# A GRU kernel on one core: the step loops written out in full

## The chip, the cores and the metric

The kernel runs on one core of a Trainium2 chip. The metric is the device time of one execution in microseconds (us), lower is better. Times are medians over runs; the profile is of one execution.

## What is computed

The input x has 8 sequences of 256 steps and 256 channels. Two residual layers follow each other:

```python
x = x + L0(x, cond, weight)   # modulated linear layer: scale by cond, matmul, normalise
x = x + L1(x, cond, ...)      # GRU over the 256 steps, state H of 8 x 256, H starts as cond

def step(H, xs):              # L1, once for each step, in order
    xz, xr, xh = xs           # X @ Wxz.T + bxz and so on, known ahead for all steps
    Z = sigmoid(xz + H @ Whz.T + bhz)
    R = sigmoid(xr + H @ Whr.T + bhr)
    H_tilda = tanh(xh + R * H @ Whh.T + bhh)
    H_new = Z * H + (1.0 - Z) * H_tilda
    return H_new, H_new @ Whq.T + bhq
```

All data is float32. Only the GRU's steps hang on one another: 256 times a small matmul of 8 columns for each gate, with a sigmoid, a tanh and an update between.

## The kernel before

Channels lie on the partitions (2 chunks of 128, `KC`), the 8 sequences in the free dimension. A prologue of some 34 us loads the weights, computes the first layer in four groups of 64 steps and splits float32 weights and inputs into bfloat16 parts (`w_part`, `x1_rest`, `x1_rest2`), whose products together give the float32 result. GpSimd makes the parts of x at lines 264 to 270 in a loop of its own, one block of 16 steps (`BLOCK`) at a time, 16 blocks.

Then come the steps. Every engine has the same loop of four passes (`ITERS`), and in a pass 64 steps (`BODY`) are written out. A step does this:

- TensorE (L597): 24 products of the reset gate from `hidden` into `chunk_bank` (`gate_products(R, ...)`), 12 of the update gate into `z_rec_bank`, one product of bulk work, in the last 8 steps of a block a bias product (L487), 24 of the candidate from `r_hidden` into `chunk_bank`, and five more of bulk work. All gate products go through the helper `rec` (L535). Bulk work is in the first four steps of a block the output product of the block before (L518, `y_bank`), and in the other twelve the input products of the block after (L526, `z_bank` and `chunk_bank`).
- ScalarE (L292): two sigmoids for R (L298), one for Z (L301), two tanh (L304), and a copy that seeds the next update gate (L286). Its sigmoid and tanh share a function table, which the compiler loads ahead of the first sigmoid of the loop body.
- VectorE (L413): R * H and its parts (L421, L425, L429), the sum of the update gate (L433), the new state by a scan (L448), and its parts and a copy (`split_h`, L322, L326, L328).
- SyncE (L227) stores a finished block of output (L224).

The order of the work is written out by hand. Engines are joined by semaphores that count steps. In a loop the step number is not known when the program is built, since `it` is a register:

```python
with pe.Fori(0, ITERS) as it:
    for s in range(BODY):
        t = it * BODY + s
```

so a wait such as `pe.wait_ge(ready[0], t + 1)` compares with a register, and an address such as `bass.ds((n + 1) * BC, BC)` is computed in registers. A pass ends with an addition and a compare-and-branch on each engine.

Of the kernel before, what the change touches and what calls it, by code (L numbers as in the profile page):

```python
# [5 lines left out]
def modulated_linear_then_gru(  # L6
# [48 lines left out]
    ITERS = T // BODY  # L55
    SLOTS = 2 * BLOCK
    NB = T // BLOCK
# [9 lines left out]
    with ctx:  # L67
# [51 lines left out]
        def high(words):  # L119

            return words.bitcast(bf16).rearrange(
                {2: "p (c two) -> p c two", 3: "p k (c two) -> p k c two",
                 4: "p g k (c two) -> p g k c two"}[len(words.shape)], two=2)[..., 1]
# [80 lines left out]
        @block.sync  # L204
        def _(sp):
            sp.dma_start(cond[:, :, :], cond_cm).then_inc(ld_cond, 16)
            for q in range(2):
                sp.sem_inc(stored[q], 16)
            for k in range(KC):
                sp.sem_inc(g_ready[k], 1)  # L210
            sp.dma_start(x[:, :, 0:GC], x_cm[:, :, 0:GC]).then_inc(ld_x[0], 16)
            sp.dma_start(w_rec[:, :, :, :], w_rec_cm).then_inc(ld_wrec, 16)
            for i in range(1, GROUPS):
                at = slice(i * GC, (i + 1) * GC)
                sp.dma_start(x[:, :, at], x_cm[:, :, at]).then_inc(ld_x[i], 16)
                if i == 1:
                    sp.dma_start(w_out[:, :, :], w_out_cm).then_inc(ld_wout, 16)
                if i == 2:
                    sp.dma_start(w_in[:, :, :, :], w_in_cm).then_inc(ld_win, 16)

            def store(n, parity):

                sp.wait_ge(res_ready, (n + 1) * KC)
                sp.dma_start(out[:, :, bass.ds(n * BC, BC)], result[:, 1 - parity, :, :]  # L224
                             ).then_inc(stored[1 - parity], 16)

            with sp.Fori(0, ITERS) as it:  # L227
                for b in range(BODY // BLOCK):
                    store(it * (BODY // BLOCK) + b, b % 2)
            store(NB, 0)  # L230
            sp.wait_ge(stored[0], 16 + 16 * (NB // 2))
            sp.wait_ge(stored[1], 16 + 16 * (NB // 2 + 1))

        @block.gpsimd
        def _(pool):
            nc.gpsimd.memset(minus_half[:, :, :], -0.5).then_inc(exponent_ready, 1)
            nc.gpsimd.memset(x1[:, :, 0:BC], 0.0)
            nc.gpsimd.memset(hidden[:, :, BLOCK:SLOTS - 1, 2::3], 0.0)
            nc.gpsimd.memset(x1[:, :, (1 + NB) * BC:], 0.0).then_inc(x1_ready, 1)
            pool.wait_ge(exponent_ready, 1)  # L240
            pool.wait_ge(d_sq_ready, 1)
            nc.gpsimd.tensor_tensor(d[:, :, :], d_sq[:, :, :], minus_half[:, :, :], ALU.pow).then_inc(d_ready, 1)

            def split_weight(w, rest, rest2, nth):
                nc.gpsimd.tensor_tensor(rest[...], w[...], high(w[...]), ALU.subtract).then_inc(bulk_rest, 1)
                pool.wait_ge(bulk_rest, nth)
                nc.gpsimd.tensor_tensor(rest2[...], rest[...], high(rest[...]), ALU.subtract).then_inc(bulk_parts, 1)

            for i in range(GROUPS):
                pool.wait_ge(lin_ready, i + 1)  # L250
                for k in range(KC):
                    add = nc.gpsimd.tensor_tensor(
                        x1[:, k, BC + i * GC:BC + (i + 1) * GC],
                        lin[:, k, :, :].rearrange("p t b -> p (t b)")[:, i * GC:(i + 1) * GC],
                        x[:, k, i * GC:(i + 1) * GC], ALU.add)
                add.then_inc(x1_ready, 1)
                if i == 0:
                    pool.wait_ge(ld_wout, 16)
                    split_weight(w_out, w_out_rest, w_out_rest2, 1)
                if i == 2:  # L260
                    pool.wait_ge(ld_win, 16)
                    split_weight(w_in, w_in_rest, w_in_rest2, 2)
            pool.wait_ge(x1_ready, 1 + GROUPS)
            with pool.Fori(0, NB) as n:
                cols = bass.ds((n + 2) * BC, BC)
                nc.gpsimd.tensor_tensor(x1_rest[:, :, cols], x1[:, :, cols], high(x1[:, :, :])[:, :, cols],
                                        ALU.subtract).then_inc(x1_own, 1)
                pool.wait_ge(x1_own, n + 1)
                nc.gpsimd.tensor_tensor(x1_rest2[:, :, cols], x1_rest[:, :, cols], high(x1_rest[:, :, :])[:, :, cols],
                                        ALU.subtract).then_inc(x1_parts, 1)  # L270

        @block.scalar
        def _(act):
            act.dma_start(w_mod[:, :, :], w_mod_cm).then_inc(ld_wmod, 16)
            act.dma_start(bias_rows[:, :, :], gate_bias).then_inc(ld_bias, 16)
            act.dma_start(z_bx_bh[:, :, :], z_bias).then_inc(ld_zbias, 16)
            act.dma_start(bq[:, :], out_bias).then_inc(ld_bq, 16)

            act.wait_ge(ld_wrec, 16)
            nc.scalar.activation(w_part[0][:, :, :, :], w_rec[:, :, :, :], ACT.Copy).then_inc(part_ready, 1)  # L280
            act.wait_ge(rest_ready, 1)
            nc.scalar.activation(w_part[1][:, :, :, :], w_rec_rest[:, :, :, :], ACT.Copy).then_inc(part_ready, 1)

            def seed_z(parity, j):

                nc.scalar.activation(  # L286
                    z_rec_bank[:, 0:KC * Z_GROUPS * B].rearrange("p (m g b) -> p m g b", m=KC, g=Z_GROUPS)[:, :, PARTS, :],
                    z_in[:, parity, :, j, :], ACT.Copy).then_inc(z_seeded, 1)

            act.wait_ge(z_seeded, 1)  # L290

            with act.Fori(0, ITERS) as it:  # L292
                for s in range(BODY):
                    t = it * BODY + s
                    p, j = s // BLOCK % 2, s % BLOCK
                    for k in range(KC):
                        act.wait_ge(pre_r[k], t + 1)
                        nc.scalar.activation(r_gate[k], pre(p, R, k, j, j + 1),  # L298
                                             ACT.Sigmoid).then_inc(r_ready[k], 1)
                    act.wait_ge(pre_z, t + 1)  # L300
                    nc.scalar.activation(scan_mul[:, :, 2::3], z_pre[:, :, :], ACT.Sigmoid, scale=-1.0)  # L301
                    for k in range(KC):
                        act.wait_ge(pre_g[k], t + 1)
                        nc.scalar.activation(hidden[:, k, (s - 1) % SLOTS, 3:3 + PART:3], pre(p, G, k, j, j + 1),  # L304
                                             ACT.Tanh).then_inc(g_ready[k], 1)
                    seed_z((s + 1) // BLOCK % 2, (s + 1) % BLOCK)

        @block.vector
        def _(dve):
# [100 lines left out]
                    out=result[:, 1 - parity, k, :], in0=y_bank[:, k * BC:(k + 1) * BC], scalar=bq[:, k:k + 1],  # L410
                    in1=x1[:, k, bass.ds(n * BC, BC)], op0=ALU.add, op1=ALU.add).then_inc(res_ready, 1)

            with dve.Fori(0, ITERS) as it:  # L413
                for s in range(BODY):
                    t = it * BODY + s
                    p, j = s // BLOCK % 2, s % BLOCK
                    n = it * (BODY // BLOCK) + s // BLOCK
# [40 lines left out]
        def _(pe):  # L458
# [135 lines left out]
                products(1, 0, 1, 2)  # L594
                products(1, 1, 1, 2).then_inc(done[1], 1)

            with pe.Fori(0, ITERS) as it:  # L597
                for s in range(BODY):
                    t = it * BODY + s
                    p, j = s // BLOCK % 2, s % BLOCK  # L600
                    n = it * (BODY // BLOCK) + s // BLOCK
                    before = (s - 1) % SLOTS


                    gate_products(R, t, p, j, lambda k, lo, hi: h_parts(k, before, lo, hi),
                                  h_ready, g_ready[1], h_rest, h_rest2, pre_r)

                    pe.wait_ge(z_seeded, t + 1)
                    for m in range(KC):
                        for k in range(KC):  # L610
                            for wp in range(PARTS):
                                mm = rec(z_rec_bank[:, m * Z_GROUPS * B:(m * Z_GROUPS + PARTS) * B], Z, m, k, wp,
                                         h_parts(k, before, 0, PARTS), m == 0 and k == 0 and wp == 0)
                    mm.then_inc(rec_z, 1)


                    bulk(6 * j, n, p)
                    if j in BIAS_AT:
                        in_bias(1 - p, *BIAS_AT[j])


                    gate_products(G, t, p, j, rh_parts, rh_ready, r_ready[1], rh_rest, rh_rest2, pre_g)


                    for i in range(1, 6):
                        bulk(6 * j + i, n, p)
# [47 lines left out]
```

## Time and profile before

| What | us |
|---|---|
| median of 3 runs | 712.47 |
| lowest and highest run | 712.17, 713.28 |
| span of the profiled execution | 711.9 |
| TensorE matmuls busy | 672.9 (95%) |
| TensorE weight loads busy | 619.7 (87%) |
| VectorE busy | 471.0 (66%) |
| ScalarE busy | 215.8 (30%) |
| GpSimd busy | 43.8 (6%) |

The profile records the span of its execution, from the first to the last instruction, and no other time of it. Busy times of engines overlap. PE is TensorE's matmul row and PEld its weight loads, DVE is VectorE, ACT is ScalarE, POOL is GpSimd, SP is SyncE. Ends of matmuls are modelled, so starts are the better measure. Register, branch and semaphore instructions do not count as busy.

### The profile page before, as it was taken

The page shows a single profiled execution, that of the slowest core. Times are in us where ns is not written, and L with a number is a line of the kernel's source. Part 1 is how long each engine was busy: PE and PEld are TensorE (multiplying, and loading weights), DVE is VectorE, ACT ScalarE, POOL GpSimd, SP SyncE. Part 2 cuts the span into 40 slices and gives each one's busy share as a digit, 9 for nine tenths or more (in the row PEclk, how much of TensorE's full clock was granted, in tenths as well). Part 3 has the DMA queues.
Part 4 walks back from the last instruction along what each step waited for, and adds up shares of the span by engine and source line. Part 5 has one row for each costly group of instructions (what it writes and reads, how often), then busy time and mean ns, then how long its engine had stood idle before and what let it go on. Part 6 is the DMA issues. An engine that isn't in the chain of part 4 may idle for free.

```text
span 711.9 us, 40676 instructions
## 1 busy us (share of the span) xinstructions
PE 672.9 (95%) x17100; PEld 619.7 (87%) x17100; DVE 471.0 (66%) x3690; ACT 215.8 (30%) x1543; POOL 43.8 (6%) x53
## 2 busy tenths in 40 slices
PE   5878999999969999999997999999996999999998
PEld 3467999999969999999986999999995999999997
DVE  4887666666746667676664766667664676767665
ACT  2012333332322333333332333333332333333332
POOL 3784000000000000000000000000000000000000
PEclk9955555555555555555555555555555555555555
DMA  7000000000000000000000000000000000000000
GB/s 247 1 2 11 4 11 5 11 5 4 12 7 11 4 4 12 3 12 4 11 6 5 12 3 12 4 11 5 8 8 6 12 4 11 5 4 12 3 11 11
DMA packets 7034, 9.45 MB, mean 13 GB/s; under 512 B 848, under 2 KB 5200, under 8 KB 6832
## 3 DMA queue, kind: packets, MB, share of 16 engines
q1 hardware_dynamic: 6288, 6.17, 2.6%
q8 instruction: 142, 2.33, 1.3%
q14 instruction: 60, 0.49, 0.2%
q10 hardware_dynamic: 544, 0.46, 0.2%
HBM read 4.40 MB, written 2.23 MB: 9 GB/s over the span
## 4 chain that ended last, share of the span: by engine, by line
PE 90%; DVE 5%; issue 3%; DMA 1%; ACT 1%; DVEq 0%; SPq 0%; ACTq 0%
PE chunk_bank L535 45%; PE z_rec_bank L535 15%; PE chunk_bank L526 12%; PE y_bank L518 9%; PE z_bank L526 6%; DMA x<-x_cm 1%; PE chunk_bank L487 1%; DVE xs L342 1%; DVE hidden L448 1%; PE chunk_bank L462 1%; DVE r_hidden L425 1%; DVE lin L352 0%; PE r_bank L462 0%; DVE bias_rows L383 0%; DVE hidden L322 0%
## 5 line engine op out<-in xcount | busy, mean ns | idle before, releaser
L535 PEld LDWEIGHTS chunk_bank<-hidden,w_part 128*128 128x128 bf16 x6144 | 194.7, 104 | 45.2 <-issue 11.5
L535 PE MATMUL chunk_bank<-hidden,w_part 128*128 128x8 bf16 x6144 | 210.9, 173 | 13.6 <-issue 10.7
L535 PE MATMUL chunk_bank<-r_hidden,w_part 128*128 128x8 bf16 x6144 | 208.7, 169 | 3.4 <-DVE r_hidden L429 2.9
L535 PEld LDWEIGHTS chunk_bank<-r_hidden,w_part 128*128 128x128 bf16 x6144 | 199.8, 106 | 4.3 <-DVE r_hidden L429 3.2
L535 PE MATMUL z_rec_bank<-hidden,w_part 128*128 128x24 bf16 x3072 | 148.9, 201 | 7.1 <-issue 7.1
L448 DVE TENSOR_TENSOR_SCAN hidden<-scan_mul,hidden 128x24 f32<-128x24 f32 x512 | 84.1, 205 | 90.2 <-ACT hidden L304 87.8
L535 PEld LDWEIGHTS z_rec_bank<-hidden,w_part 128*128 128x128 bf16 x3072 | 123.9, 112 | 7.4 <-issue 7.4
L421 DVE TENSOR_TENSOR r_hidden<-r_bank,hidden 128x8 f32<-128x8 f32 x256 | 42.6, 166 | 129.7 <-ACT r_bank L298 129.7
L301 ACT ACTIVATE scan_mul<-z_pre 128x16 f32<-128x16 f32 x256 | 57.3, 224 | 209.1 <-DVE z_pre L433 209.1
L298 ACT ACTIVATE r_bank<-chunk_bank 128x8 f32<-128x8 f32 x256 | 41.5, 162 | 244.3 <-PE chunk_bank L535 244.3
L304 ACT ACTIVATE hidden<-chunk_bank 128x8 f32<-128x8 f32 x512 | 74.2, 183 | 0.6 <-PE chunk_bank L535 0.6
L429 DVE TENSOR_TENSOR r_hidden<-r_hidden 128x8 f32<-128x8 f32 x512 | 73.9, 173 | 0.0
L425 DVE TENSOR_TENSOR r_hidden<-r_hidden 128x8 f32<-128x8 f32 x512 | 73.1, 171 | 0.0
L322 DVE TENSOR_TENSOR hidden<-hidden 128x8 f32<-128x8 f32 x514 | 73.0, 174 | 0.0
L326 DVE TENSOR_TENSOR hidden<-hidden 128x8 f32<-128x8 f32 x514 | 73.0, 174 | 0.0
L526 PE MATMUL chunk_bank<-x_rest,w_in 128*128 x256 | 67.7, 306 | 0.0
L518 PE MATMUL y_bank<-hidden,w_out 128*128 128x128 bf16 x192 | 67.3, 352 | 0.0
L433 DVE TENSOR_REDUCE z_pre<-z_rec_bank 128x16 f32<-128x64 f32 x256 | 55.5, 217 | 6.6 <-PE z_rec_bank L535 6.6
L518 PE MATMUL y_bank<-hidden,w_out_rest 128*128 128x128 bf16 x192 | 55.3, 349 | 0.0
L526 PE MATMUL chunk_bank<-x,w_in_rest 128*128 x256 | 50.6, 286 | 0.0
L286 ACT ACTIVATE z_rec_bank<-z_in 128x16 f32<-128x16 f32 x256 | 47.4, 185 | 0.0
L328 DVE COPY hidden<-hidden 128x16 f32<-128x16 f32 x257 | 45.1, 175 | 0.0
(74 smaller groups left out, 622.8 us busy)
## 6 DMA issues: line engine op xcount, KB each, us to landing
out_cm<-result SPq DMA_DIRECT2D x17, 128.0 KB, 2.2
x<-x_cm SPq DMA_DIRECT2D x4, 512.0 KB, 9.5
w_rec<-w_rec_cm SPq DMA_DIRECT2D x1, 768.0 KB, 8.4
w_in<-w_in_cm SPq DMA_DIRECT2D x1, 768.0 KB, 10.1
w_mod<-w_mod_cm ACTq DMA_DIRECT2D x1, 256.0 KB, 3.0
w_out<-w_out_cm SPq DMA_DIRECT2D x1, 256.0 KB, 9.2
bias_rows<-gate_bias ACTq DMA_DIRECT2D x1, 192.0 KB, 3.1
cond<-cond_cm SPq DMA_DIRECT2D x1, 8.0 KB, 2.5
```

Of the source, the lines that this page charges most:

```text
L286: nc.scalar.activation(z_rec_bank[:, 0:KC * Z_GROUPS * B].rearrange("p (m g b) -> p m g b", m=KC, g=Z_GROUPS)[:, :, PARTS, :], z_in[:, par ...
L301: nc.scalar.activation(scan_mul[:, :, 2::3], z_pre[:, :, :], ACT.Sigmoid, scale=-1.0)
L304: nc.scalar.activation(hidden[:, k, (s - 1) % SLOTS, 3:3 + PART:3], pre(p, G, k, j, j + 1), ACT.Tanh).then_inc(g_ready[k], 1)
L322: nc.vector.tensor_tensor(h_word(k, slot, 1), h_word(k, slot), h_parts(k, slot, 0, 1), ALU.subtract).then_inc(h_rest[k], 1)
L326: nc.vector.tensor_tensor(h_word(k, slot, 2), h_word(k, slot, 1), h_parts(k, slot, 1, 2), ALU.subtract).then_inc(h_rest2[k], 1)
L425: nc.vector.tensor_tensor(r_hidden[:, k, 1, :], r_hidden[:, k, 0, :], rh_parts(k, 0, 1), ALU.subtract).then_inc(rh_rest[k], 1)
L429: nc.vector.tensor_tensor(r_hidden[:, k, 2, :], r_hidden[:, k, 1, :], rh_parts(k, 1, 2), ALU.subtract).then_inc(rh_rest2[k], 1)
L433: nc.vector.tensor_reduce(z_pre[:, :, :], z_rec_bank[:, 0:KC * Z_GROUPS * B].rearrange("p (m g b) -> p m b g", m=KC, g=Z_GROUPS), axis=myb ...
L448: nc.vector.tensor_tensor_scan(hidden[:, k, s % SLOTS, 0:PART], scan_mul[:, k, :], hidden[:, k, before, 2:2 + PART], 0.0, ALU.mult, ALU.ad ...
L518: mm = nc.tensor.matmul(y_bank[:, m * BC:(m + 1) * BC], W_OUT[wp][:, k, cols], h_parts(k, slice((1 - p) * BLOCK, (2 - p) * BLOCK), part, p ...
L526: mm = nc.tensor.matmul(pre(1 - p, gate, m, 0, BLOCK), W_IN[wp][:, gate, k, cols], X1[part][:, k, bass.ds((n + 2) * BC, BC)], start=first ...
L535: return nc.tensor.matmul(cols, w_part[wp][:, gate, k, m * P:(m + 1) * P], moving, start=first, stop=True, skip_group_check=True)
```

## The change

The loops over four passes, and GpSimd's over 16 blocks, become loops of Python: all 256 steps are written out on every engine, `it` and `n` are numbers, and every wait and address is a constant. Nothing else is edited.

```diff
--- before.py
+++ after.py
@@ -224,7 +224,7 @@
                 sp.dma_start(out[:, :, bass.ds(n * BC, BC)], result[:, 1 - parity, :, :]
                              ).then_inc(stored[1 - parity], 16)
 
-            with sp.Fori(0, ITERS) as it:
+            for it in range(ITERS):
                 for b in range(BODY // BLOCK):
                     store(it * (BODY // BLOCK) + b, b % 2)
             store(NB, 0)
@@ -261,7 +261,7 @@
                     pool.wait_ge(ld_win, 16)
                     split_weight(w_in, w_in_rest, w_in_rest2, 2)
             pool.wait_ge(x1_ready, 1 + GROUPS)
-            with pool.Fori(0, NB) as n:
+            for n in range(NB):
                 cols = bass.ds((n + 2) * BC, BC)
                 nc.gpsimd.tensor_tensor(x1_rest[:, :, cols], x1[:, :, cols], high(x1[:, :, :])[:, :, cols],
                                         ALU.subtract).then_inc(x1_own, 1)
@@ -289,7 +289,7 @@
 
             act.wait_ge(z_seeded, 1)
 
-            with act.Fori(0, ITERS) as it:
+            for it in range(ITERS):
                 for s in range(BODY):
                     t = it * BODY + s
                     p, j = s // BLOCK % 2, s % BLOCK
@@ -410,7 +410,7 @@
                     out=result[:, 1 - parity, k, :], in0=y_bank[:, k * BC:(k + 1) * BC], scalar=bq[:, k:k + 1],
                     in1=x1[:, k, bass.ds(n * BC, BC)], op0=ALU.add, op1=ALU.add).then_inc(res_ready, 1)
 
-            with dve.Fori(0, ITERS) as it:
+            for it in range(ITERS):
                 for s in range(BODY):
                     t = it * BODY + s
                     p, j = s // BLOCK % 2, s % BLOCK
@@ -594,7 +594,7 @@
                 products(1, 0, 1, 2)
                 products(1, 1, 1, 2).then_inc(done[1], 1)
 
-            with pe.Fori(0, ITERS) as it:
+            for it in range(ITERS):
                 for s in range(BODY):
                     t = it * BODY + s
                     p, j = s // BLOCK % 2, s % BLOCK
```

On TensorE the place between the first pass and the second. Before, the end of the loop body and (after the branch back) its start, apart in the program:

```order
L526 MATMUL chunk_bank<-x_rest,w_in 128x128
L526 MATMUL chunk_bank<-x_rest,w_in_rest 128x128
L526 MATMUL chunk_bank<-x_rest,w_in 128x128
L597 REGISTER_ALU
L597 COMPARE_AND_BRANCH
```

```order
L597 ISA
L535 MATMUL chunk_bank<-hidden,w_part 128x8 x24
L535 MATMUL z_rec_bank<-hidden,w_part 128x24 x12
L518 MATMUL y_bank<-hidden,w_out 128x128
L535 MATMUL chunk_bank<-r_hidden,w_part 128x8 x24
```

Now, between step 63 and step 64 (counted from 0):

```order
L526 MATMUL chunk_bank<-x_rest,w_in 128x128
L526 MATMUL chunk_bank<-x_rest,w_in_rest 128x128
L526 MATMUL chunk_bank<-x_rest,w_in 128x128
L535 MATMUL chunk_bank<-hidden,w_part 128x8 x24
L535 MATMUL z_rec_bank<-hidden,w_part 128x24 x12
L518 MATMUL y_bank<-hidden,w_out 128x128
L535 MATMUL chunk_bank<-r_hidden,w_part 128x8 x24
```

The branch and the register instructions are gone, and the matmuls stand in the same order. On ScalarE, the entry of the loop and the first steps, as a piece of the difference:

```order
 L280 ACTIVATE w_part<-w_rec 128x1536
 L282 ACTIVATE w_part<-w_rec_rest 128x1536
-L292 UNCONDITIONAL_BRANCH
-L292 ISA
 L298 ACT_TABLE_LOAD
 L298 ACTIVATE r_bank<-chunk_bank 128x8
```

The table load stands once ahead of the first step in both; in the loop it ran once in each pass, now it runs once in all. On GpSimd, at lines 264 to 270:

```order
-L264 UNCONDITIONAL_BRANCH
-L264 ISA
-L266 ISA
 L266 TENSOR_TENSOR x_rest<-x 128x2x128
-L268 REGISTER_ALU
-L269 ISA
 L269 TENSOR_TENSOR x_rest<-x_rest 128x2x128
-L264 REGISTER_ALU
-L264 COMPARE_AND_BRANCH
+L266 TENSOR_TENSOR x_rest<-x 128x2x128
+L269 TENSOR_TENSOR x_rest<-x_rest 128x2x128
```

The branch and four register instructions of a round are gone, and the 16 pairs of subtractions follow one another.

## Rows read from the trace of the kernel before

**Rows 1.** The page: span, busy times of the engines, and TensorE's clock in 40 slices.

```profile
span 711.9 us, 40676 instructions
...
PE 672.9 (95%) x17100; PEld 619.7 (87%) x17100; DVE 471.0 (66%) x3690; ACT 215.8 (30%) x1543; POOL 43.8 (6%) x53
...
PEclk9955555555555555555555555555555555555555
```

**Rows 2.** Busy time by stretch: start:end, length, engines (x instructions), clock, DMA share, GB/s.

```profile
41.00:63.00 22.00, 19.23 (x409) 16.45 (x408) 18.76 (x89) 4.52 (x36) 19.06 (x32) 0.50 0.03 9
548.00:706.00 158.00, 158.00 (x4191) 148.44 (x4189) 106.67 (x897) 50.56 (x376) 0.00 (x0) 0.50 0.03 7
```

**Rows 3.** Waits of the whole span: total us, times, longest us.

```profile
PE chunk_bank L535 <- issue: 10.7, 3, 3.7
...
PE z_rec_bank L535 <- issue: 7.1, 3, 2.4
```

**Rows 4.** Timeline at the first jump: start us, us, engine, operation, [idle before <- releaser].

```profile
202.93 0.82 PE L535 MATMUL chunk_bank<-hidden,w_part 128*128 128x8 bf16 x24
...
207.71 1.28 ACT L298 ACT_TABLE_LOAD   x1 [2.45 <-issue]
...
208.86 0.80 PE L535 MATMUL chunk_bank<-hidden,w_part 128*128 128x8 bf16 x24 [3.34 <-issue]
...
211.93 0.60 PE L535 MATMUL z_rec_bank<-hidden,w_part 128*128 128x24 bf16 x12 [2.27 <-issue]
...
214.05 0.81 PE L535 MATMUL chunk_bank<-hidden,w_part 128*128 128x8 bf16 x24
```

**Rows 5.** Timeline of TensorE at the end of a block inside a pass.

```profile
162.73 0.82 PE L535 MATMUL chunk_bank<-hidden,w_part 128*128 128x8 bf16 x24
...
165.18 0.82 PE L535 MATMUL chunk_bank<-hidden,w_part 128*128 128x8 bf16 x24
...
167.96 0.81 PE L535 MATMUL chunk_bank<-hidden,w_part 128*128 128x8 bf16 x24
```

**Rows 6.** The page: a DMA queue, its packets, MB and share.

```profile
q8 instruction: 142, 2.33, 1.3%
```

**Rows 7.** Timeline of TensorE around the second and the third jump.

```profile
369.62 0.82 PE L535 MATMUL chunk_bank<-hidden,w_part 128*128 128x8 bf16 x24
...
381.19 0.81 PE L535 MATMUL chunk_bank<-hidden,w_part 128*128 128x8 bf16 x24
...
536.77 0.82 PE L535 MATMUL chunk_bank<-hidden,w_part 128*128 128x8 bf16 x24
...
548.37 0.81 PE L535 MATMUL chunk_bank<-hidden,w_part 128*128 128x8 bf16 x24
```

**Rows 8.** Timeline at the end of an in-step, TensorE and VectorE.

```profile
202.66 0.31 PE L526 MATMUL chunk_bank<-x_rest,w_in_rest 128*128 x1
...
202.67 0.32 DVE L448 TENSOR_TENSOR_SCAN hidden<-scan_mul,hidden 128x24 f32<-128x24 f32 x2 [0.42 <-ACT hidden L304]
202.76 0.31 PE L526 MATMUL chunk_bank<-x_rest,w_in 128*128 x1
```

**Rows 9.** Timeline of VectorE: the parts of the state before the loop and in it.

```profile
10.09 0.29 DVE L322 TENSOR_TENSOR hidden<-hidden 128x8 f32<-128x8 f32 x2
10.30 0.28 DVE L326 TENSOR_TENSOR hidden<-hidden 128x8 f32<-128x8 f32 x2
...
202.91 0.28 DVE L322 TENSOR_TENSOR hidden<-hidden 128x8 f32<-128x8 f32 x2
203.12 0.28 DVE L326 TENSOR_TENSOR hidden<-hidden 128x8 f32<-128x8 f32 x2
```

**Rows 10.** Timeline of GpSimd: pairs with constant waits and with register waits.

```profile
32.72 2.75 POOL L245 TENSOR_TENSOR w_in_rest<-w_in 128x1536 f32<-128x1536 f32 x1
35.54 2.76 POOL L247 TENSOR_TENSOR w_in_rest<-w_in_rest 128x1536 f32<-128x1536 f32 x1
...
41.97 0.61 POOL L269 TENSOR_TENSOR x_rest<-x_rest  x1 [0.18 <-POOL x_rest L266]
```

## The prediction, made before the changed kernel ran

> **What bounds the kernel now.** I read the page first. [...] The table of stretches says more: in the 158 us from 548 to 706 the matmul row is busy for all 158.00 us [rows 2]. Inside a pass of 64 steps nothing of length is lost, so a change that leaves the matmuls alone can only gain between passes, or by handshakes too short for that table.
>
> The list of waits then shows what lies between passes. TensorE has two kinds of idle time put down to "issue", that is, to nothing the profile shows: 10.7 us before the first product of a step and 7.1 us before the update-gate products, each 3 times [rows 3]. Three is the number of times that a loop of four passes jumps back. Entering the loop and leaving it show no such pause.
>
> The timeline at the first jump shows the shape. The last step of the pass starts at 202.93. Its successor should start some 2.4 us later and starts at 208.86. It runs its 24 reset-gate products, then TensorE stands still again until 211.93; the step after that starts at 214.05 [rows 4]. ScalarE loads its function table again at 207.71 (1.28 us), inside the same pause. Undisturbed, the same pair of steps, from the last of one block of 16 to the second of the next, runs from 162.73 to 167.96: 5.23 us [rows 5].
>
> Why twice: the instruction queue q8 fetched 142 packets with 2.33 MB [rows 6]. That is 16.4 KB a packet and, with the 34,200 matmuls and weight loads of the page, about 68 bytes an instruction: the program text is fetched while it runs, again in every pass, one packet in about 4.7 us of the 672 us of steps. My reading is that the jump back finds its target not fetched (first pause), and the packet behind it not fetched either (second pause, after the 24 products and their weight loads that still lay in the first one).
>
> **The change part by part.**
>
> *The three jumps back.* From the start of the pass's last step to the start of the second step of the next: 214.05 - 202.93 = 11.12 us [rows 4]; 381.19 - 369.62 = 11.57; 548.37 - 536.77 = 11.60 [rows 7]. Less 5.23 each, that is 5.89, 6.34 and 6.37, **18.60 us** in sum. All engines stand in these times, so nothing covers them and nothing is due that they hide. The order of the changed program has no branch at these places. The term is -18.60. Its ends: it can't exceed 18.60, since no more is lost there; if one of the three places kept its second pause, the least of which is some 2.3 us (7.1 us over three [rows 3]), it would be 16.3.
>
> [...]
>
> *What takes the place of the pause.* The fetch of straight text. TensorE's matmuls are the same, so the bytes are about the same and come at the same one packet in 4.7 us; within a pass, where the text is straight already, the window from 548 to 706 holds some 33 such packets and not one shows an idle matmul row. Cost: 0.
>
> *Register arithmetic in a step.* Each step loses one REGISTER_ALU on TensorE, ScalarE and VectorE, and the address registers for the columns of x. A step comes in two kinds. Four of each 16 do output products, and take 2.78 us against 2.45 [rows 5], with TensorE's own work as their bound; registers can't matter there. In the other 12 (in-steps) the last x product starts at 202.76, its neighbours stand 0.10 apart, and the next step starts at 202.93: about 0.06 us of waiting for the chain of tanh, scan (202.67) and first product [rows 8]. If waits on constants were quicker than waits on registers by that much or more, 192 such steps would give at most 192 x 0.06 = 11.5 us. At the other end an effect could only be nil: no instruction is added. The nearest row decides. The same two VectorE operations, L322 and L326, run once ahead of the loop with constant waits, 10.09 to 10.30, and in the loop with register waits, 202.91 to 203.12 [rows 9]: 0.21 us both times. I take 0. The register operations are also issued while their engine waits anyway: VectorE sits idle 0.42 us before the scan [rows 8].
>
> *ScalarE's table load.* Three of four loads go. They lie in the pauses (207.71 to 208.99 against products that start at 208.86 and end later [rows 4]), and are in the 18.60 already.
>
> *GpSimd's loop of 16.* Here registers do show. Between L266 and L269 lies 0.18 us; between the like pair L245 and L247, with constants, 35.54 - 32.72 - 2.75 = 0.07 [rows 10]. So about 0.10 x 16 = 1.6 us of GpSimd's time goes. It is not on TensorE's path, its product is wanted far later. But while GpSimd works, VectorE is slow: in the window from 41 to 63 us TensorE did 409 matmuls in 22 us, against 4191 in 158 us later [rows 2]; at the later rate 409 take 15.4 us, so 6.6 us (30%) are lost to the two engines in each other's way. If the loss goes by time, a phase shorter by 1.6 us gives 0.5 us back. If VectorE lives off the gaps, and these shrink from 0.18 to 0.08, it could lose 45% (half as much again) of 20.4 us, 2.6 us more. GpSimd's own work, 16 pairs of 0.6 + 0.6 us, is the same, so I take a value near the first end, **+0.3 us**.
>
> *SyncE's loop of stores* issues the same 17 stores. Each is waited for two blocks later. Cost 0.
>
> **Sum:** -18.60 + 0 + 0 + 0.3 = -18.3 us on a span of 711.9, so 693.6. The runs of before have a median of 712.47, 0.6 above the span; with the same distance the time is **694.2 us**.
>
> **The rivals.**
>
> *A: slower, because straight text starves TensorE.* A packet has 4.7 us to arrive in, and after a jump TensorE waits 3.3 to 3.7 us for one, so the margin is about 1 us. A whole program of some 140 packets in a row never read before, with more of VectorE's and ScalarE's text beside it, could miss at crossings. A miss costs what the second pause costs, 2.3 us. The change becomes a loss from the eighth exposed crossing (8 x 2.3 = 18.4). If all of the about 100 crossings of the passes that were repeats missed, it would be 694.2 + 230 = 924 us. Against it: the first pass reads text that was never read before either and shows no pause. Chance 0.04.
>
> *B: waits on constants are quicker.* Then the in-steps fall to TensorE's own pace: down to 694.2 - 11.5 = 682.7 us. Against it, rows 9; for it, only that those are waits of VectorE for itself and the chain goes between engines. Chance 0.06, most of it for a part of that gain.
>
> *C: the pause is not the jump's.* If the text were cut or fetched so that the same places pause without a branch, the time would stay near 712.5. For it: the profile names no cause. Against it: passes join at three places, pauses are at those three, and block ends inside a pass have none. Chance 0.03. [...]
>
> *D: TensorE's clock comes up without the pauses.* In-steps would lose half of one x product's 0.10 us, 192 x 0.05 = 10 us, and output steps up to the 0.33 us by which they exceed in-steps [rows 5], 64 x 0.33 = 21 us: about 663 us. Against it: the clock stays at 0.50 through 158 us with no pause [rows 2]. Chance 0.02. [...]
>
> **How the numbers follow.** My forecast holds 0.85; B 0.06, A 0.04, C 0.03, D 0.02. The predicted time is the forecast's 694.2. Its bounds: 712.47 - 18.60 - 0.5 = 693.4 below; above, 712.47 - 18.60 + 2.6 + 2.3 (one exposed packet) = 698.8. I reach down to 690.0 for a third of B's gain, and up to 699.0. A measurement of this kernel can tell about 0.2% (1.4 us) from no change. Faster by more than that: forecast, B and D, 0.93; the same: C, 0.03; slower: A, 0.04.
>
> **What would show it.** In the new profile: no idle time "issue" before L535 on TensorE; span near 693.6; a pair of steps across each former jump 5.23 us; q8 about as many packets as before, within a few; one table load in ScalarE's steps; L266 to L269 0.08 us on GpSimd; steps of the same 2.4 and 2.8 us; clock 0.50. I am wrong if pauses show at packet distance (A), if the in-steps are shorter by some hundredths of a microsecond (B), or if the phase from 41 to 63 us takes more than 2.6 us longer.

## The result

| | before | changed |
|---|---|---|
| median of 4 runs, us | 712.76 | 696.14 |
| lowest and highest run | 712.17, 713.28 | 695.11, 696.31 |
| span of the profiled execution | 711.9 | 693.2 |

The ratio is 0.9757, 95% interval 0.9741 to 0.9773: faster by 2.4%. The medians lie 16.6 us apart. The forecast was 694.2 with a range of 690.0 to 699.0. The spans of the changed kernel's other three runs are 694.2 to 694.3, so the profiled one is some 1 us shorter than is usual.

From the page of the changed kernel (span, engines, clock in 40 slices, the instruction queue):

```profile
span 693.2 us, 39573 instructions
...
PE 672.2 (97%) x17100; PEld 620.1 (89%) x17100; DVE 468.3 (68%) x3690; ACT 211.9 (31%) x1540; POOL 43.8 (6%) x53
...
PEclk9955555555555555555555555555555555555555
...
q8 instruction: 133, 2.18, 1.2%
```

Against [rows 1, 6]: the same matmuls in a span 18.7 us shorter, the clock as before, and 133 packets of text instead of 142, three fewer for each jump. The list of waits has no idle time "issue" before L535 any more; [rows 3] had 10.7 and 7.1 us of it. It has a new entry:

```profile
ACT L298 <- PE chunk_bank L535: 18.2, 1, 18.2
```

The timeline of TensorE where the first jump was, the starts of steps 63, 64 and 65:

```profile
202.88 0.82 PE L535 MATMUL chunk_bank<-hidden,w_part 128*128 128x8 bf16 x24
...
205.32 0.81 PE L535 MATMUL chunk_bank<-hidden,w_part 128*128 128x8 bf16 x24
...
208.09 0.81 PE L535 MATMUL chunk_bank<-hidden,w_part 128*128 128x8 bf16 x24
```

From 202.88 to 208.09 are 5.21 us, where [rows 4] had 11.12 and the undisturbed pair of [rows 5] 5.23.

Start of the steps, before (first fence) and changed (second): ScalarE's table load, TensorE's first product, ScalarE's first sigmoid.

```profile
33.34 1.28 ACT L298 ACT_TABLE_LOAD   x1 [16.88 <-DVE z_rec_bank L400]
...
33.88 0.78 PE L535 MATMUL chunk_bank<-hidden,w_part 128*128 128x8 bf16 x24
...
34.63 0.16 ACT L298 ACTIVATE r_bank<-chunk_bank 128x8 f32<-128x8 f32 x1
```

```profile
33.05 0.78 PE L535 MATMUL chunk_bank<-hidden,w_part 128*128 128x8 bf16 x24
...
33.81 1.28 ACT L298 ACT_TABLE_LOAD   x1 [18.24 <-PE chunk_bank L535]
...
35.11 0.16 ACT L298 ACTIVATE r_bank<-chunk_bank 128x8 f32<-128x8 f32 x1
```

Before, the load was done when the first products were: 0.75 us from first product to sigmoid. Now the load starts only after them, 2.06 us. The program's order shows why: the compiler puts the load ahead of the first sigmoid. In the loop form the branch into the loop carried the wait for `z_seeded`, and the load behind it waited for nothing more; in the written-out form the load itself has become the instruction that waits for `pre_r[0]`, TensorE's first result. ScalarE's program with its waits, before and changed:

```
L292 UNCONDITIONAL_BRANCH [waits z_seeded]
L292 ISA
L298 ACT_TABLE_LOAD
L298 ACTIVATE r_bank<-chunk_bank 128x8 [waits pre_r0]
```

```
L298 ACT_TABLE_LOAD [waits pre_r0]
L298 ACTIVATE r_bank<-chunk_bank 128x8 [waits z_seeded]
```

GpSimd in the changed kernel:

```profile
34.71 2.75 POOL L247 TENSOR_TENSOR w_in_rest<-w_in_rest 128x1536 f32<-128x1536 f32 x1
...
41.29 0.62 POOL L266 TENSOR_TENSOR x_rest<-x 128x256 f32<-128x256 f32 x1
41.99 0.61 POOL L269 TENSOR_TENSOR x_rest<-x_rest 128x256 f32<-128x256 f32 x1
```

L266 to L269 is 0.70 us from start to start, less 0.62 of work: 0.08 of gap, where [rows 10] had 0.18. L247, GpSimd's last operation on weights, starts here 0.83 us earlier than in [rows 10], 34.71 for 35.54: this execution's prologue was that much shorter, and none of the edits lies ahead of it.

### The profile page after: what moved, and what is told of

Read it like the earlier page. It is cut to its first block, busy times and chain, and to the rows that moved or that the text cites. A ratio compares the mean times of both kernels' runs of the same rounds, so it can differ in the third digit from the quotient of the medians.

```text
span 693.2 us, 39573 instructions
## 1 busy us (share of the span) xinstructions
PE 672.2 (97%) x17100; PEld 620.1 (89%) x17100; DVE 468.3 (68%) x3690; ACT 211.9 (31%) x1540; POOL 43.8 (6%) x53
## 4 chain that ended last, share of the span: by engine, by line
PE 93%; DVE 5%; DMA 1%; ACT 1%; issue 0%; SPq 0%; DVEq 0%; ACTq 0%
PE chunk_bank L535 47%; PE z_rec_bank L535 16%; PE chunk_bank L526 12%; PE y_bank L518 9%; PE z_bank L526 6%; PE chunk_bank L487 1%; DMA x<-x_cm 1%; DVE xs L342 1%; PE chunk_bank L462 1%; DVE r_hidden L425 1%; DVE r_hidden L429 1%; DVE hidden L322 0%; PE r_bank L462 0%; DVE bias_rows L383 0%; DVE hidden L326 0%; DVE hidden L448 0%
## 5 line engine op out<-in xcount | busy, mean ns | idle before, releaser
L535 PEld LDWEIGHTS chunk_bank<-hidden,w_part 128*128 128x128 bf16 x6144 | 194.8, 104 | 32.6 <-DVE hidden L326 1.8
L535 PE MATMUL chunk_bank<-r_hidden,w_part 128*128 128x8 bf16 x6144 | 209.2, 169 | 5.1 <-DVE r_hidden L429 2.3
L535 PE MATMUL chunk_bank<-hidden,w_part 128*128 128x8 bf16 x6144 | 210.9, 173 | 2.0 <-DVE hidden L326 1.3
L535 PEld LDWEIGHTS chunk_bank<-r_hidden,w_part 128*128 128x128 bf16 x6144 | 200.0, 106 | 6.3 <-DVE r_hidden L429 2.8
L535 PE MATMUL z_rec_bank<-hidden,w_part 128*128 128x24 bf16 x3072 | 148.8, 201 | 0.0
L448 DVE TENSOR_TENSOR_SCAN hidden<-scan_mul,hidden 128x24 f32<-128x24 f32 x512 | 81.7, 201 | 90.8 <-ACT hidden L304 87.2
L421 DVE TENSOR_TENSOR r_hidden<-r_bank,hidden 128x8 f32<-128x8 f32 x256 | 42.7, 167 | 120.6 <-ACT r_bank L298 120.6
L535 PEld LDWEIGHTS z_rec_bank<-hidden,w_part 128*128 128x128 bf16 x3072 | 123.9, 112 | 0.0
L425 DVE TENSOR_TENSOR r_hidden<-r_hidden 128x8 f32<-128x8 f32 x512 | 74.1, 174 | 0.0
L322 DVE TENSOR_TENSOR hidden<-hidden 128x8 f32<-128x8 f32 x514 | 73.9, 176 | 0.0
L326 DVE TENSOR_TENSOR hidden<-hidden 128x8 f32<-128x8 f32 x514 | 73.6, 175 | 0.0
L429 DVE TENSOR_TENSOR r_hidden<-r_hidden 128x8 f32<-128x8 f32 x512 | 73.6, 173 | 0.0
L526 PE MATMUL chunk_bank<-x_rest,w_in 128*128 128x128 bf16 x256 | 67.7, 306 | 0.0
L526 PE MATMUL chunk_bank<-x,w_in_rest 128*128 128x128 bf16 x256 | 50.7, 286 | 0.0
L328 DVE COPY hidden<-hidden 128x16 f32<-128x16 f32 x257 | 44.1, 172 | 0.0
```

The source lines that it names most:

```text
L322: nc.vector.tensor_tensor(h_word(k, slot, 1), h_word(k, slot), h_parts(k, slot, 0, 1), ALU.subtract).then_inc(h_rest[k], 1)
L326: nc.vector.tensor_tensor(h_word(k, slot, 2), h_word(k, slot, 1), h_parts(k, slot, 1, 2), ALU.subtract).then_inc(h_rest2[k], 1)
L425: nc.vector.tensor_tensor(r_hidden[:, k, 1, :], r_hidden[:, k, 0, :], rh_parts(k, 0, 1), ALU.subtract).then_inc(rh_rest[k], 1)
L429: nc.vector.tensor_tensor(r_hidden[:, k, 2, :], r_hidden[:, k, 1, :], rh_parts(k, 1, 2), ALU.subtract).then_inc(rh_rest2[k], 1)
L448: nc.vector.tensor_tensor_scan(hidden[:, k, s % SLOTS, 0:PART], scan_mul[:, k, :], hidden[:, k, before, 2:2 + PART], 0.0, ALU.mult, ALU.ad ...
L526: mm = nc.tensor.matmul(pre(1 - p, gate, m, 0, BLOCK), W_IN[wp][:, gate, k, cols], X1[part][:, k, bass.ds((n + 2) * BC, BC)], start=first ...
```

## The experiments

Twelve kernels ran, four at a time beside the kernel before, whose medians there were 713.68 us (e1 to e4), 713.72 (e5 to e8) and 714.61 (e9 to e12). In this section "a jump costs" is the time from the scan (L448) of step 63 to that of step 64 and its like, less the 2.47 us which it is undisturbed (2.46 to 2.47 in the changed kernel). For the kernel before that gives 5.89, 6.35 and 6.38 us.

### Whose jump is it? Experiments 1 to 3

The changed kernel with one engine's loop put back: TensorE's (e1), VectorE's (e2), ScalarE's (e3).

```diff
-            for it in range(ITERS):
+            with pe.Fori(0, ITERS) as it:
```

> Only TensorE keeps its loop of four passes; the other four engines have all steps written out. Theory (TensorE's own jump sets the pause): both pauses stay at each of the three jumps, 5.9 to 6.4 us each; span 693.2 + 18.6 = about 712, or 711 to 713. Rival (all engines pause together and TensorE merely waits for VectorE or ScalarE): the pauses shrink to under 3 us each and the span is below 703.

> Only VectorE keeps its loop. Before, VectorE came back from its jump at 208.6, some 2.4 us after the time at which it was wanted. Theory (each engine pays for its own jump, and TensorE's hides the others): TensorE waits about 2.1 to 2.4 us for VectorE at each of three jumps; span 693.2 + 6 to 7 = about 700. Rival (VectorE's pause was only caused by TensorE's): span stays within 1 us of 693.2.

> Only ScalarE keeps its loop. Before, it stood 2.4 us after its branch and then loaded its function table again in 1.28 us, ready at 208.99 where the sigmoid would be wanted at about 206.1. Theory: 2.5 to 3 us at each of three jumps, less 1.2 us once because the first table load again runs ahead of the first product; span 693.2 + 8.5 - 1.2 = about 700.5. Rival (the table load fits into idle time): 2.4 us less 0.9 us of idle time, 1.5 us each, span 693.2 + 4.5 - 1.2 = 696.5.

Measured, one run each: e1 713.60 us, span 711.7; e2 703.58, span 701.6; e3 702.99, span 701.0. The waits of e1, then the timeline of e2 and of e3 at the first jump:

```profile
PE chunk_bank L535 <- issue: 9.2, 3, 3.2
...
PE z_rec_bank L535 <- issue: 7.5, 3, 2.5
```

```profile
209.93 0.17 DVE L421 TENSOR_TENSOR r_hidden<-r_bank,hidden 128x8 f32<-128x8 f32 x1 [2.94 <-issue]
...
210.15 0.80 PE L535 MATMUL chunk_bank<-r_hidden,w_part 128*128 128x8 bf16 x24 [2.28 <-DVE r_hidden L421]
```

```profile
206.89 1.28 ACT L298 ACT_TABLE_LOAD   x1 [2.54 <-issue]
...
208.60 0.80 PE L535 MATMUL chunk_bank<-r_hidden,w_part 128*128 128x8 bf16 x24 [2.70 <-DVE r_hidden L421]
```

e1 has both of TensorE's pauses back, 9.2 + 7.5 us over three jumps, and its jumps cost 5.75 to 5.91 us: nearly all of the 18.6. In e2 VectorE stands 2.94 us and TensorE waits 2.28 for it; a jump costs 2.2 to 2.5. In e3 ScalarE comes back after 2.54 us and loads its table, and TensorE waits 2.70; a jump costs 2.8 to 2.9. So every engine pays for its own jump, and the longest, TensorE's, hid the others. Writing out TensorE's steps alone was not run; by e3 some 3 x 2.8 = 8.4 us of the 18.6 should stay, an estimate. The table load of e3 did not fit into idle time, as its rival had it.

### Registers or jumps? Experiment 4

All steps written out, but the first three passes of three engines stand in loops that run once:

```diff
-            for it in range(ITERS):
+            for it in one_pass_loops(pe, ITERS):
...
+def one_pass_loops(eng, times):
+    for first in range(times - 1):
+        with eng.Fori(0, 2, 2) as zero:
+            yield zero + first
+    yield times - 1
```

> All steps written out, but on TensorE, VectorE and ScalarE the first three passes stand each in a loop that runs once: waits and addresses come from registers as before, each pass ends in a compare-and-branch that is not taken, and the fourth pass has constants. Theory (the taken jump costs, registers cost nothing): no pause, steps as long in passes 1 to 3 as in pass 4 within 0.01 us on the mean, span within 1.5 us of 693.2 (the first table load runs early again, up to 1.2 us less). Rival (register waits slow the steps): passes 1 to 3 longer than pass 4 by up to 0.06 us in each in-step, 2.9 us a pass. Rival (a compare-and-branch costs even when not taken): a pause of microseconds at the three joints.

Measured: 695.94 us (695.13 to 696.59, 4 runs), ratio 0.9751 (0.9734 to 0.9768), span 694.6. No pause. The scans of steps 80 and 127 (registers), then of 208 and 255 (constants):

```profile
249.03 0.31 DVE L448 TENSOR_TENSOR_SCAN hidden<-scan_mul,hidden 128x24 f32<-128x24 f32 x2 [0.45 <-ACT hidden L304]
...
367.32 0.32 DVE L448 TENSOR_TENSOR_SCAN hidden<-scan_mul,hidden 128x24 f32<-128x24 f32 x2 [0.42 <-ACT hidden L304]
...
570.85 0.32 DVE L448 TENSOR_TENSOR_SCAN hidden<-scan_mul,hidden 128x24 f32<-128x24 f32 x2 [0.45 <-ACT hidden L304]
...
688.94 0.32 DVE L448 TENSOR_TENSOR_SCAN hidden<-scan_mul,hidden 128x24 f32<-128x24 f32 x2 [0.42 <-ACT hidden L304]
```

47 steps take 118.29 us with registers and 118.09 with constants: 0.004 us a step, far from the 0.06 of rival B. A compare-and-branch that is not taken leaves no pause: the periods over the three joints are the undisturbed 2.47 us. The whole gain is that of the jumps back.

The traces time the branches too: TensorE's (PEldq is its sequencer) of the kernel before and of e4, then that of GpSimd's short loop in the kernel before (count; least, median and most ns; first and last start):

```profile
L597 PEldq COMPARE_BRANCH  x4: 83/4070/4287, 204.8 to 705.8; - x4
L21 PEldq COMPARE_BRANCH  x3: 74/74/99, 206.0 to 527.8; - x3
L264 POOLq COMPARE_BRANCH  x16: 40/45/54, 42.0 to 62.6; - x16
```

TensorE's branch takes 3.9 to 4.3 us the three times that it jumps back and 0.08 us the fourth time, when it does not. GpSimd's jumps back 15 times and never takes more than 0.05 us; a whole round of it is 1.37 us, against 1.28 written out. So GpSimd's jump back costs at most 1.37 - 1.28 = 0.09 us. Dear is TensorE's over 64 (or, in e5, 32) written-out steps, which has its target fetched again: a packet of q8 starts 0.9 to 1.6 us after the branch, as the next section shows.

### What is in a jump? Experiments 5 to 8 and 12

e5 is the kernel before with 32 steps in a pass:

```diff
-    BODY = 4 * BLOCK
+    BODY = 2 * BLOCK
```

> The loops of the kernel before with 32 steps in a pass and eight passes, so seven jumps back instead of three. Theory (a jump costs a fixed 5.9 to 6.4 us, whatever the length of the body): span 711.9 + 4 x 6.2 = 736.7, time about 738. Rival (the pause pays for bringing in the body, so it goes by its length): pauses of some 3 us, seven of them 21 us, span about 715.

Measured, one run: 735.05 us, span 733.3. The waits:

```profile
PE chunk_bank L535 <- issue: 20.3, 7, 3.3
...
PE z_rec_bank L535 <- issue: 16.3, 7, 2.5
```

Seven times each, at much the same length for half the body: a fixed price, 5.2 to 5.9 us here, a little under what was expected.

e6 and e7 are the kernel before with TensorE's loop head on slot 0 or 224 of a fetch block. I took the block for one packet of q8 (each is 16,384 bytes in the traces of both) and its length for 256 instructions, which e7 bears out:

```diff
-            with pe.Fori(0, ITERS) as it:
+            with nc.Fori(0, ITERS, engines=(pe.engine,), head_slot={pe.engine: 0}) as it:
```

> The kernel before, with TensorE's loop head placed on the first slot of a fetch block (a block being one 16 KB packet of text), nothing else changed. Theory (second pause = the packet behind the target's, asked for only once the target runs, and reached after 24 products because the target lies near the end of its packet): a full packet lasts some 4.7 us, so the second pause goes: pauses of 3.3 to 3.7 us alone, span 711.9 - 7.1 = 704.8, or up to 1 us less or more. Rival (second pause caused by the update-gate products or by another engine): it stays before the update-gate products, span 711.9.

> The same with TensorE's loop head on slot 224 of the block, 32 instructions before its end. Theory: the second pause moves to a place some 14 to 16 products into the reset gate's 24, and each jump costs 6 to 6.5 us in sum as before, span 711 to 713. Rival: second pause stays before the update-gate products.

Measured, one run each: e6 704.26 us, span 702.5; e7 714.11, span 712.2. The waits of e6, where "issue" stands before L535 once; and the timeline of e7 at the first jump:

```profile
PE chunk_bank L535 <- issue: 8.5, 3, 2.8
```

```profile
209.60 0.57 PE L535 MATMUL chunk_bank<-hidden,w_part 128*128 128x8 bf16 x15 [2.88 <-issue]
212.59 0.39 PE L535 MATMUL chunk_bank<-hidden,w_part 128*128 128x8 bf16 x9 [2.41 <-issue]
```

In e6 the second pause is gone at all three jumps, and a jump costs 2.95 to 3.10 us. In e7 it stands after 15 of the 24 products, where the end of the block now falls (15 products with their weight loads are 30 instructions, and from slot 224 a block of 256 has 32 left), and not before the update gate. So the second pause is the packet behind the target's.

The trace has the start of every packet of q8. At all jumps of the kernel before and of e1, e5, e6 and e7 a packet starts 0.9 to 1.6 us after TensorE's branch, 2.5 to 3.1 us ahead of the first product; the next packet starts 0.4 to 1.0 us after that product. Where TensorE needs that next one early, it goes on 2.9 to 3.5 us after the first product, whether it has done 15 products by then or 24. In e6 the packet comes at the same time, but nothing waits for it.

e8 adds `hint_back_edge=True` to the kernel before; e12 combines it with slot 0:

```diff
-            with pe.Fori(0, ITERS) as it:
+            with nc.Fori(0, ITERS, engines=(pe.engine,), hint_back_edge=True) as it:
```

The loops of ScalarE and VectorE have the same edit, and TensorE's of e12 has `head_slot={pe.engine: 0}` beside it. In both traces a BRANCH_PREFETCH_HINT runs at the head of each of the four passes on each of the three engines, in 0.03 to 0.06 us; it is called the hint here. In e8 the one of TensorE's second pass starts at 207.53, behind a branch from 205.62 to 207.47. What it does is read off the packets below.

> [...] Loops, registers and jumps stay. Theory (the pause is the fetch of the target, not the jump or the registers): the first pause goes, and the second with it if the following packet is asked for in time; span 693 to 702, best guess 696. Rival (the jump itself, the drain of the engine or the register work costs the 6 us): span stays at 711.9.

> The kernel before, in its loops, with the branch prefetch hint on three engines and TensorE's loop head on slot 0 of its fetch block. If first pause (shortened by the hint from about 3.4 to 1.3 us) and second pause (gone with the head on slot 0) are separate fetches: each jump costs 1.3 to 2 us, span 693.3 + 4 to 6 = 697 to 700. Rival (the hint's own fetch and the placement exclude one another): no better than 702.5.

Measured: e8 709.24 us (708.57 to 710.71, 4 runs), ratio 0.994 (0.9922 to 0.9957), span 706.3; e12 698.18 us in one run, span 696.4. The timeline at the first jump, of e8 and of e12:

```profile
206.55 1.28 ACT L298 ACT_TABLE_LOAD   x1 [0.42 <-issue]
...
207.73 0.78 PE L535 MATMUL chunk_bank<-hidden,w_part 128*128 128x8 bf16 x23 [1.34 <-issue]
...
210.62 0.17 PE L535 MATMUL chunk_bank<-hidden,w_part 128*128 128x8 bf16 x1 [2.11 <-issue]
```

```profile
206.51 1.28 ACT L298 ACT_TABLE_LOAD   x1 [0.42 <-issue]
...
208.22 0.81 PE L535 MATMUL chunk_bank<-r_hidden,w_part 128*128 128x8 bf16 x24 [0.48 <-DVE r_hidden L421]
```

In e8 ScalarE's wait for its text fell from 2.45 us [rows 4] to 0.42 and TensorE's first pause from 3.34 to 1.34 (1.96 and 1.77 at the other two jumps), but the second stayed, 2.11. A jump costs 3.7 to 4.5 us, and my expectation of a span of 693 to 702 was too good: I had hoped that the hint brings the following packet too. In e12 the whole list of waits has one "issue" before TensorE's L535, at the second jump:

```profile
PE chunk_bank L535 <- issue: 0.4, 1, 0.4
```

A jump costs 0.7 to 0.8 us there, most of it ScalarE's table load, for which VectorE and then TensorE wait (0.48 us). That is better than the 1.3 to 2 us expected. Loops that keep their jumps come within 3.2 us of the written-out span, in one run.

The packets show what the hint changes. Without it one packet starts just before each branch (0.2 to 0.7 us in the kernel before, 1.7 to 1.9 in e6), and another 1.0 to 1.6 us after it, ahead of the first product. With it none starts between the branch and the first product. There is only the one at that same place, 0.0 to 0.7 us before the branch in e8 and 1.7 to 2.0 in e12, and q8 moves three packets fewer (142 and 139, 139 and 136). I read from this that the packet before the branch holds text behind the branch, and is wasted, without the hint, and holds the target's text with it; and that the placement, with which it starts over a microsecond earlier before the branch, gives it the lead that it needs. The trace does not name the text of a packet.

By the packets and e6 and e7, TensorE waits at each jump of the kernel before 3.3 to 3.7 us for the target's packet and 2.3 to 2.4 us for the one behind it. In the straight text of the changed kernel no matmul of TensorE has more than 0.01 us of idle time before it from 63 us on, while q8 goes on moving its packets.

### The new cost, and GpSimd: experiments 9 to 11

e9 is the changed kernel with the table loaded early by a sigmoid whose result is overwritten later:

```diff
+            act.wait_ge(exponent_ready, 1)
             act.wait_ge(rest_ready, 1)
...
+            nc.scalar.activation(scan_mul[:, :, 2::3], minus_half[:, :, :], ACT.Sigmoid)
             act.wait_ge(z_seeded, 1)
```

e10 is the changed kernel with GpSimd's pairs spread over the steps, and e11 has both:

```diff
             for n in range(NB):
+                pool.wait_ge(h_rest2[1], n * BLOCK + 1)
                 cols = bass.ds((n + 2) * BC, BC)
...
                 pool.wait_ge(x1_own, n + 1)
+                pool.wait_ge(h_rest2[1], n * BLOCK + 2)
```

> The changed kernel with one more sigmoid on ScalarE, of data that is thrown away, ahead of its wait for the first step, so that the function table is loaded before the first product instead of after it. Theory (the written-out form made the first table load wait for TensorE and so put it on the path): from the first reset-gate product to the first sigmoid 0.75 us instead of 2.06, as in the kernel before; but step 0 stands under GpSimd's long operations until about 37.5 us anyway, so 0.3 to 1.3 us less in the span, time some 695.3. Rival (GpSimd's operations decide alone when step 0 ends): no change, within 0.3 us.

> The changed kernel with GpSimd's 16 pairs of subtractions on x spread over the steps: the pair for a block starts in the first two steps of the block before it, each at the end of VectorE's split of the state, where VectorE idles 0.4 us and TensorE has 0.3 us of slack. Theory (steps 1 to 6 are long only because VectorE stands still under GpSimd): 5.7 us of excess in steps 1 to 5 go, steps 1 and 2 of each block grow by no more than 0.05 us; span about 688, time about 690.5, ratio to before some 0.968. Rival (the loss goes by GpSimd's work wherever it lies): some 0.2 us for each of 32 operations, the same total, span within 1 us of 693.

> The changed kernel with both, the early table load and the spread subtractions. If the two gains are independent they add: span about 687, time about 689.5, ratio to before some 0.966.

Five runs each of e9 to e11. The end of the prologue varies from run to run: L247 starts at 34.66 to 36.90 in the traces of this case. The last column leaves that out: it is the time from the start of GpSimd's L247, which none of these edits touches, to the scan of step 7.

| | median (range), us | ratio (interval) | span | L247 to scan of step 7 |
|---|---|---|---|---|
| before | | | 711.9 | 64.90 - 35.54 = 29.36 |
| changed | 696.14 (695.11 to 696.31) | 0.9757 (0.9741 to 0.9773) | 693.2 | 64.87 - 34.71 = 30.16 |
| e9 | 695.33 (694.97 to 696.12) | 0.9730 (0.9717 to 0.9743) | 693.4 | 64.84 - 35.56 = 29.28 |
| e10 | 688.72 (687.88 to 689.78) | 0.9635 (0.9622 to 0.9649) | 687.3 | 59.27 - 35.95 = 23.32 |
| e11 | 689.50 (688.80 to 689.92) | 0.9644 (0.9631 to 0.9657) | 687.7 | 59.38 - 36.12 = 23.26 |

ScalarE in e9, far ahead of the first step:

```profile
16.11 1.28 ACT L291 ACT_TABLE_LOAD   x1
```

The late load cost 30.16 - 29.28 = 0.9 us of the 1.3 by which the sigmoid was late; the rest went under GpSimd's operations. The other traces bear this out: e1 and e2, which have the late load, give 30.15 and 30.16; e3 and e4, which load early again, 29.28 and 29.34. GpSimd's tighter loop is what lies between e9 and the kernel before: 29.28 - 29.36 = -0.1 us; of the other kernels with the old loop e5, e6, e8 and e12 give 29.35 to 29.38, and e7 29.55. The ratios of changed and e9 overlap, so by the runs alone neither is shown; the timelines show both.

GpSimd in e10, the second operation of a pair (L271 here is L269 before), in a block's second step; it has waited 1.92 us since the first:

```profile
82.18 0.61 POOL L271 TENSOR_TENSOR x_rest<-x_rest 128x256 f32<-128x256 f32 x1 [1.92 <-DVE hidden L328]
```

The pair no longer holds VectorE up. Steps 1 to 5, in the changed kernel 4.43, 3.84, 3.84, 3.84 and 2.75 us from scan to scan, take 2.76, 2.76, 2.68, 2.39 and 2.39, the length of any others of their kind, and so do the first steps of every later block. The rival, that the loss goes by GpSimd's work wherever it lies, falls. This is the fastest version, 1.2% under the changed kernel by the ratios to before. In e11 the early table gains nothing more (23.26 against 23.32): step 0 then ends when GpSimd's long operations of the prologue do.

In the trace of the kernel before, VectorE's operations with two inputs in SBUF (L322, L326, L425, L429, L448) take 0.17 to 0.21 us each from 548 to 706, and up to 0.54 to 0.62 under GpSimd's from 41 to 63. Those with an input in PSUM (L421) take 0.17 us in both stretches. The copy L328 stretches too, from 0.17 to 0.60 at 44.79, though it has one SBUF input. What the two engines share, no run shows.

## Why the prediction was right, and where it was off

**The three jumps, -18.60.** Right: the three periods from scan to scan fell from 8.36, 8.82 and 8.85 to 2.46 each, -18.6 us. e4 shows that it is the jump back, the times of the branches and packets that it is the fetch of its target, and e6 and e7 that the two pauses are two fetches, as read from the packets of [rows 6] and the two gaps of [rows 4]. That all engines stand in these times was right as well, though each for its own fetch (e1 to e3; a packet of q14, the other instruction queue, starts 1.0 us after each of VectorE's jumps in e2 and 0.9 us after each of ScalarE's in e3, and q8 moves 133 packets in both, as in the changed kernel).

**Straight text at no cost.** Right. No pause at a packet's end in 256 steps; rival A did not come.

**Register arithmetic at 0.** Right; [rows 9] had it right, and e4 gives 0.004 us a step. Rival B falls. C falls because no pause is left at the three places, and D because the clock stays at 0.5.

**The table load.** This step failed: it said that the three loads that go lie in the pauses, and overlooked the one that stays. Writing the steps out took away the branch that stood between the wait and the load, and the load came to wait for TensorE. It cost 0.9 us. The program's order with its waits shows it before any run.

**GpSimd, +0.3.** The range was right (a gain of 0.5 to a loss of 2.6), the value slightly off: -0.1. The gap fell by 0.10 us a pair as worked out. What GpSimd's phase costs the steps, 6.6 us in the estimate, was about right: spread out it gives 6.0 back.

**From the span to the time.** The sum predicted a span of 693.6; the profiled one is 693.2, the others 694.2 to 694.3. The median came out 1.9 us above the forecast. I had put 0.6 us between span and time, which set one execution's span against the median of others. The changed kernel's own runs lie 1.9 to 2.0 us above their spans, and so do e1 to e3. That is 1.3 us of the miss; 0.9 of table load and -0.4 of GpSimd make up 0.5 of the rest. That the profiled span came so near the sum is luck: with these two terms the sum is 694.1, as the other runs have it, and the profiled execution's prologue happened to be 0.8 us shorter.

Not tried: the kernel before with far fewer than 32 steps in a pass, as GpSimd's short loop has it, to see from what length on a jump back pauses.

## What to carry to other kernels

Idle time that no instruction explains, as often as a long loop jumps back, may be the fetch of its head, as the 5.9 to 6.4 us a jump were here: read it off the timeline across the jump against the same pair of steps elsewhere, and price each engine's jump alone, since the longest (TensorE's, 5.75 to 5.91 us) hid the others (2.2 to 2.9) here. If writing the loop out is too large, place the head at the start of a fetch block and give the hint; alone they save 9.6 and 6.2 us of 18.6 here, together 16.5. After such an edit look at what each compiler-placed instruction now waits for, and put GpSimd's bulk work where VectorE idles.

## What was not expected of the hardware

- The second fetch. A jump to a head near the end of its packet cost TensorE two waits, 3.3 to 3.7 and 2.3 to 2.4 us; the hint shortened the first, to 1.3 to 2.0, and left the second at 1.9 to 2.4, which only the placement removed.
- GpSimd's short loop has no such pause: its branches took 0.04 to 0.05 us each, and a round 1.37 us against 1.28 written out.
- What hint and placement save adds up: a jump costs 5.9 to 6.4 us with neither, 3.7 to 4.5 with the hint, 3.0 to 3.1 with the placement and 0.7 to 0.8 with both. The packet that I take for the hinted one starts where one was due anyway, 0.0 to 0.7 us before the branch without the placement and 1.7 to 2.0 with it.
- 32 operations of GpSimd of 0.6 us, each started as VectorE ends its split of the state, cost nothing that can be seen; in a row they cost 29.28 - 23.26 = 6.0 us (e9 against e11; the medians are 5.8 apart).
